# Gathering the messages one step later, behind the first filters of the convolution

**Trace summary.** How to read it: one execution, slowest core, us unless ns; L and a number is a source line. 1 busy time by engine, 2 the same in 40 slices (tenths; PEclk the granted TensorE clock), 3 DMA queues, 4 the chain that set the end, 5 groups by cost and what they waited for, 6 DMA issues and landing times.

```text
span 373.9 us, 6331 instructions
## 1 busy us (share of the span) xinstructions
PE 337.8 (90%) x2077; PEld 293.8 (79%) x2077; DVE 244.2 (65%) x552; ACT 156.1 (42%) x289; POOL 114.2 (31%) x92
## 2 busy tenths in 40 slices
PE   0479899989999899989999899989999899999992
PEld 0366899769987799769987799768987799779981
DVE  2679967588338857488348856588347857485254
ACT  1246625552445405552445505552335505562141
POOL 2137151510542041610643041610643041602400
PEclk9995699999999999999999999999999999999997
DMA  6723110120202021120203011120002110001001
GB/s 197 224 64 79 36 56 3 56 58 29 86 1 86 30 67 48 46 68 28 84 0 84 28 58 54 33 80 29 28 0 84 28 56 0 1 0 51 7 0 56
DMA packets 29031, 18.90 MB, mean 51 GB/s; under 512 B 3155, under 2 KB 28886, under 8 KB 28886
## 3 DMA queue, kind: packets, MB, share of 16 engines
q1 hardware_dynamic: 27718, 18.62, 17.1%
q10 hardware_dynamic: 1296, 0.07, 0.3%
HBM read 14.49 MB, written 4.19 MB: 50 GB/s over the span
## 4 chain that ended last, share of the span: by engine, by line
PE 75%; DVE 9%; issue 7%; ACT 4%; DMA 2%; ACTq 1%; DVEq 1%
PE conv_bank L1001 42%; PE gate_bank L1001 9%; PE front_bank L1125 8%; PE front_bank L1088 4%; PE front_bank L1001 3%; PE front_bank L1114 3%; DMA bn<-in_L_gnn_bn_m 2%; DVE stats L751 2%; PE front_bank L1106 2%; PE gate_bank L1163 2%; PE front_bank L1071 2%; ACT edge L530 1%; DVE scratch L878 1%; PE front_bank L1096 1%; DVE edge L847 1%
## 5 line engine op out<-in xcount | busy, mean ns | idle before, releaser
L1001 PE MATMUL conv_bank<-leaf_hi,filt_hi 128*128 128x256 f32 x320 | 96.1, 300 | 1.2 <-ACT leaf_hi L559 1.2
L1001 PE MATMUL conv_bank<-leaf_lo,filt_hi 128*128 128x256 f32 x320 | 92.3, 288 | 0.0
L1001 PE MATMUL conv_bank<-leaf_hi,filt_lo 128*128 128x256 f32 x320 | 92.1, 288 | 0.0
L1001 PEld LDWEIGHTS conv_bank<-leaf_hi,filt_hi 128*128 128x128 f32 x320 | 61.7, 193 | 2.0 <-ACT leaf_hi L559 1.6
L1001 PEld LDWEIGHTS conv_bank<-leaf_lo,filt_hi 128*128 128x128 f32 x320 | 61.7, 193 | 0.2
L441 POOL TENSOR_TENSOR scratch<-hT,scratch 128x512 f32<-128x512 f32 x16 | 24.4, 1553 | 122.3 <-DVE scratch L790 122.3
L1001 PEld LDWEIGHTS conv_bank<-leaf_hi,filt_lo 128*128 128x128 f32 x320 | 61.4, 192 | 0.0
L860 DVE SCALAR_TENSOR_TENSOR xc_lo<-scratch,xc_hi 128x512 fp32r<-128x512 f32 x16 | 18.6, 1167 | 39.6 <-ACT xc_hi L550 32.8
L1125 PE MATMUL front_bank<-edge,msg 128*128 128x256 f32 x128 | 30.3, 382 | 9.6 <-issue 9.6
L781 DVE SCALAR_TENSOR_TENSOR hT_lo<-front_bank,hT_hi 128x512 fp32r<-128x512 f32 x16 | 11.0, 691 | 37.7 <-ACT hT_hi L595 37.7
L1125 PEld LDWEIGHTS front_bank<-edge,msg 128*128 128x128 f32 x128 | 23.7, 189 | 15.1 <-issue 11.8
(11 more groups left out here) (154 smaller groups left out, 779.1 us busy)
## 6 DMA issues: line engine op xcount, KB each, us to landing
adj_sb<-in_adj SPq DMA_DIRECT2D x32, 256.0 KB, 2.7
x_ring<-in_x SPq DMA_DIRECT2D x8, 512.0 KB, 3.9
out<-x_ring SPq DMA_DIRECT2D x16, 256.0 KB, 2.3
scratch<-in_L_gnn_conv_w SPq DMA_DIRECT2D x1, 1088.0 KB, 6.9
edge<-in_L_gnn_w_ih SPq DMA_DIRECT2D x1, 384.0 KB, 8.7
edge<-in_L_gnn_w_hh SPq DMA_DIRECT2D x1, 192.0 KB, 6.4
edge<-in_L_gnn_conv_w ACTq DMA_DIRECT2D x1, 64.0 KB, 3.1
edge<-in_L_gnn_w_msg SPq DMA_DIRECT2D x1, 64.0 KB
```

What stands on the lines that cost most here:

```text
L1001: last = pe.matmul(out_ap, lhs, rhs, start=start and n == 0, stop=stop and n == len(terms) - 1)
```

**Starting point.**

- time, median of 3 runs: 375.6 us (375.18 to 376.82)
- the profiled execution's own time: 375.69 us
- its span: 373.9 us
- mean granted TensorE clock: 0.97
- PE busy: 337.8 us (90%)
- DVE busy: 244.2 us (65%)
- ACT busy: 156.1 us (42%)
- POOL busy: 114.2 us (31%)

**Computes.**

```python
h = jnp.maximum(_layernorm(x, axis=-1), 0.0)
# ---- one GNN layer on h ----
c = relu(bn1(conv1d(h, conv1_w, width 1)))
x_conv = relu(bn2(conv1d(c, conv2_w, width 17)) + h)
s = h @ w_se.T + b_se                              # 3 coordinates for each node
dist = sq[:, :, None] + sq[:, None, :] - 2.0 * jnp.einsum('bnd,bmd->bnm', s, s)
A = jnp.exp(-dist) * adj                           # edge weights
msg = relu(h @ w_msg.T + b_msg)
x_nmp = jnp.einsum('bnm,bmd->bnd', A, msg)         # the gathering of the messages
gi = concatenate([x_conv, x_nmp]) @ w_ih.T + b_ih
gh = h @ w_hh.T + b_hh
r = sigmoid(gi_r + gh_r);  z = sigmoid(gi_z + gh_z)
n = tanh(gi_n + r * gh_n)
out = x + (1.0 - z) * n + z * h
```

**Patch.** PE's gathering of group g, for groups 1 to 7, is issued in step g+1 behind CV_BB and ahead of the turning of the state, instead of at the end of step g. ACT and DVE, which copy the gathered messages out of PSUM in two parts (`gathered_hi`, `gathered_lo`), do it in step g+1 as before, but later in it: ACT behind its copy of CV_BB's result, DVE behind the normalisation and the finishing of the first half of the output.

```diff
@@ ACT, step @@
                 if back and not second:
                     new_state(gb - 1, 1)
-                    gathered_hi(gb)
                 if back:
                     shared(gb, 0, CV_BB)
+                    if not second:
+                        gathered_hi(gb)
@@ DVE, step @@
                 if back and not second:
                     blend(hT[par], gb - 1, 1)
-                    gathered_lo(gb)
-                    finish(slot_two_before(it, par), gb - 1, 0)
...
+                if back and not second:
+                    finish(slot_two_before(it, par), gb - 1, 0)
+                    gathered_lo(gb)
                 if back:
                     section_b(gb)
@@ PE, step @@
                     need_filters(1)
                     conv(par, gb, CV_BB, B, (B,), q_ready, 2 * gb)
                     if not second:
+                        gather(gb, 0)
+                        gather(gb, 1)
                         turn_state(gb - 1, 0)
...
-                if front and not first:
-                    gather(g, 0)
-                    gather(g, 1)
                 if not front:
                     turn_state(gb, 0)
                     turn_state(gb, 1)
```

**Outcome.** Change in run time: +9.7%.

The changed kernel takes 412.36 us (median, 411.07 to 413.35), the kernel before 375.5 us in the same comparison: a ratio of 1.0972, with a 95% interval of 1.0929 to 1.1016. The change costs 36.9 us.

The account below looks back on a forecast made before the run. The prediction took a loop through PE and DVE to bound the kernel at the seam between groups. Gathers 27 us and clock 15 us, together 42 us, gave 417 us, lowered to 414 us; range 399 to 424 us, 8 times in 10.

Parts of the forecast that it names:

- two releases fall together: At the seam, end of gathering and end of DVE's line 878 both release the filters; they still start at about 128.0 us.
- The two gathers, once free: On PE behind the filters, gathers that filled a wait now cost about 3.8 us at each of 7 seams, 27 us.
- PE loses its clock: PE idle 5.2 us per seam drops to 1.2 GHz; 5.5 us of it lose about 2.1 us, seven seams 15 us.
- A little was taken off the sum of 417 us: Whole kernel: 417 us lowered to 414 us, because the clock may fall late or come back sooner.
- The other side: Most seams: line 878 ends well before PE's wait, filters fill its 1.64 us, 364 us; chance of over 0.5% faster 0.03.

**Why the prediction was right.**

The kernel became slower because the change put PE's first filters right behind the last gate product, where they must wait, 4.6 to 5.2 us at six seams and 2.6 us at the last, for DVE to read the candidate gate out of the same PSUM bank; the gathering that used to fill this window now follows the filters on PE's path, and the empty window also halves PE's clock. The change took the time from 375.5 to 412.4 us. With the bank conflict removed (the last gate product put in another bank), the same new order took 365.0 us, which shows that the bank is the cause.

The forecast was 414 us with a range of 399 to 424; 412.4 us was measured. Its steps:

- *The filters can't start earlier, because two releases fall together and DVE's read of conv bank 0 ends where it did.* The mechanism held: after the change the filters start 0.05 to 0.15 us behind the read, which at the seam compared comes 17.5 us after the first distances of the step in both traces. But that the two releases fall together was read from one seam, and that seam is the exception. There the read came last, 0.18 us behind the gathering. At five others the gathering came last, by 0.1 to 0.3 us, and at the last seam by 0.5 us. So over the seven seams the filters start 1.6 us earlier behind the read than they did, a term that the forecast put at nothing. The wait is there because the filters overwrite what DVE has still to read. The Trainium skill, "PSUM — Partial Sum Buffer", section "PSUM bank collisions raise a hardware error", asks for semaphores by bank and quadrant, or more simply by bank; no run here shows what happens without them.
- *The two gathers, once free, now cost 3.8 us at each of seven seams, 27 us.* The mechanism was right and the size too high. With the window filled by extra gathers that are thrown away, so that the clock stayed up, the kernel took 399.6 us: 23.8 us above the kernel before, 3.4 us a seam. The chain of waits gives 3.45 us for the 16 matmuls in one run, and the seven seams 24.2 us. The forecast added the durations of two halves that each had their own start and end, and took off too little for the overlap.
- *Idle for about 5 us at each seam, PE loses its clock, and about 5.5 us at the lower level cost 2.1 us a seam, 15 us.* This held, in size too. The clock fell from 1.00 to 0.50 at each of the seven seams, and in the seam that was looked at closely it was back about 5 us after work began. From the first filter to the turning of the state the seven seams take 14.9 us longer with the empty window than with the filled one: 2.1 to 2.4 us at each of six seams, and 1.45 us at the last, where no next group is normalised, the wait is shorter, and the 15 filters took 2.83 us and not 3.57. The two kernels differ by less, 412.4 - 399.6 = 12.8 us, because the extra gathers hold the filters a little, as the gathers did before the change.
- *A little was taken off the sum of 417 us, because the clock might fall late or come back soon.* The sum was indeed too large, but not for this reason: the clock's term was right, the gathers' was nearly 3 us too large, and the 1.6 us of the filters' earlier start were left out. That the 3 us taken off bring the forecast so near is luck.
- *The other side: if the read ended well before PE's wait, the filters would fill the 1.64 us gap and give 364 us.* This did not happen in the changed kernel. It is what the kernel does once the last gate product writes another bank: 365.0 us.
- Moving the copies of the gathered messages on ACT and DVE played no part that can be measured: with PE's order alone changed the kernel took 410.95 us, inside the interval of the whole change.

**What to carry to other kernels.**

Before work is moved out of the way of other work, look for every release of what stands behind it, and not only for the one that the wait is put down to. Here two releases fell within 0.3 us of each other at six of seven seams, so removing one gave nothing and cost the filling; only both together paid (one alone 0.0%, the other alone 9.7% slower, both 2.9% faster). Work that fills a wait is free where it stands and cost its full length in its new place, and when the wait was left empty on PE, the clock was a second bill: here 14.9 us beside 24.2. How near two releases are is read at every seam and not at one: the one seam that was read had them in the other order than the six others.

**What the runs showed of the hardware.**

Work that is thrown away can pay for itself: 112 recorded matmuls more in the empty window made the kernel 12.8 us faster than the window left empty. The clock alone is worth 14.9 us of this, and the extra gathers take some back, because they end a little later than the read. PE's gap of 1.5 to 1.6 us at six of the seven seams, which the kernel before and the run with the extra gathers both have, left the clock at 1.00. With the waits of 4.6 to 5.2 us it fell to 0.50, and with the wait of 2.56 us at the last seam too, there within 1 us after the filters had begun.

At the full clock, 256-column passes, each with a weight load of its own, followed each other at 0.122 us (14 of them from 161.77 to 163.48 us in the run with the other bank). The Trainium skill, "TensorE: Matmul & The Clock Gate", section "Wait — 56ns, not 53.3ns?", gives for back-to-back matmuls at the full clock columns ÷ 2.4 GHz and 2.5 ns, an estimate of 109 ns. The two differ, the measurement decides, and no run here looked into why. So the fall of the clock stretched these passes by 0.214 / 0.122 = 1.75 and not by 2.
